# A fused transformer block on eight cores: thirteen query units ahead of attention, halo keys later, one layer norm on GpSimd

## What was changed

Thirteen query units instead of eight run ahead of attention, with banks 6 and 7 in turn. The other 51 all go in halves: the first half of a unit in an even step and the second in the odd step behind it, and ScalarE empties the bank at the head of the next even step. (Before, steps 0 to 10 had a whole unit each, and from step 11 on a unit began in an odd step and ended in an even one.) The keys of the halo are made one or two tiles later in the first stage. The second layer norm of the first three tiles, which falls inside attention, is applied by GpSimd instead of ScalarE. The four loads of the residual near the end are issued one after another, 4 units of the last down projection apart, and later than before.

```diff
     def keys_at(i):
-        if i in (4, 5):
-            return ((0, i - 4),)
-        if i in (6, 7):
-            return ((1, i - 6),)
+        if i == 5:
+            return ((0, 0),)
+        if i == 6:
+            return ((0, 1), (1, 0))
+        if i == 7:
+            return ((1, 1),)
...
+    PRE = 13
+
     def q_bank(n):
-        return 6 + n % 2 if n < 8 else 7
+        return 6 + n % 2 if n < PRE else 7
...
     def q_at(n):
-        if n < 11:
-            return 8 + n, (0, 1)
-        if n < 101:
-            return 19 + (n - 11) // 2, ((n - 11) % 2,)
+        if n < 2 * (64 - PRE):
+            return PRE + n // 2, (n % 2,)
         return None
 
     def q_done(n):
-        if 1 <= n <= 11:
-            return 7 + n
-        if 13 <= n <= 101 and n % 2 == 1:
-            return 19 + (n - 13) // 2
+        if 2 <= n <= 2 * (64 - PRE) and n % 2 == 0:
+            return PRE + (n - 2) // 2
         return None
 
     def q_ready(eng, n):
-        if n < 8 and n % 2 == 0:
+        if n < PRE and n % 2 == 0:
             eng.wait_ge(v_q, n // 2 + 1)
         else:
-            eng.wait_ge(a_q, n // 2 + 1 if n < 8 else n - 3)
+            eng.wait_ge(a_q, n // 2 + 1 if n < PRE else PRE // 2 + n - PRE + 1)
...
         def sink_transpose(it):
             pe.wait_ge(v_sx, 2 * (it + 1))
+            if it == 0:
+                q_ready(pe, PRE - 1)
...
-        for n in range(8):
+        for n in range(PRE):
             q_half(n, 0)
             q_half(n, 1)
...
-            if o_done(n - 2) is not None and o_done(n - 2) % 4 == 3:
-                ln2_apply(o_done(n - 2) // 4)          # ScalarE, in attention
...
                 if G == 3:
-                    act.wait_ge(t_dg, 231 + 33)
                     for tp in range(4):
+                        act.wait_ge(t_dg, 231 + 44 + 4 * tp)
                         b = x1_buf(8 + tp)
...
         for t in range(10):                            # GpSimd
             o_rsqrt(t)
+            if t < O_IN // 4:
+                pool.wait_ge(v_nb, t + 1)
+                if t >= 1:
+                    pool.wait_ge(m_xnt, 32 * t)
+                if t == 0:
+                    pool.wait_ge(m_dsum[0], 32 * (D_ATT // 2))
+                pool.tensor_scalar(xnt, x1t[x1_buf(t)], bag[t % 2][:, 3:4], bag[t % 2][:, 4:5],
+                                   ALU.mult, ALU.add).then_inc(a_xn, 1)
```

More of the change, by code:

```diff
@@ L539, in q_half @@
                 pe.wait_ge(m_wq[s], 16 * wq_uses(head))
-                if n >= 8:
+                if n > PRE:
                     q_ready(pe, n - 1)
@@ L927, in _ @@
         dve.wait_ge(m_mask, 48)
-        for n in range(0, 8, 2):
+        for n in range(0, PRE, 2):
             q_evacuate(n)
@@ L1283, in ln2_apply @@
             act.activation(xnt, x1t[x1_buf(t)], AF.Identity, bias=nb, scale=rs).then_inc(a_xn, 1)
-        for n in range(1, 8, 2):
+        for n in range(1, PRE, 2):
             q_evacuate(n)
```

## What the kernel has to compute

```python
x = x + attention(layernorm(x), wq, wk, wv, wo)      # x is 4 x 4096 x 2048, fp32
x = x + ffn(layernorm(x), gate_w, up_w, down_w, ...) # silu(gate) * up, inner size 5632

def attention(x, ...):   # 16 query heads, 4 key heads, head size 128
    mask = (k <= q) & ((k < 4) | (k >= q - 256 + 1))   # 4 sink keys, window of 256
    scores = q @ k.T / sqrt(128)                       # per head
    return softmax(where(mask, scores, floor)) @ v @ wo.T
```

## Where the time went without the edit

| what | value |
|---|---|
| median of 3 runs | 2377.38 us (2377.09 to 2378.39) |
| the profiled execution | 2377.87 us, span 2376.3 us |
| spans of the 8 cores | 2367.3 to 2376.3 us |
| TensorE busy | 2338.7 us (98%) |
| VectorE busy | 1279.2 us (54%) |
| ScalarE busy | 782.7 us (33%) |
| GpSimd busy | 190.1 us (8%) |
| DMA | mean 145 GB/s |

### Its profile

The page is one execution under the profiler, slowest core; times in us unless marked ns, Lnnn a source line. Parts: engine busy times, 40 slices in busy tenths (PEclk is TensorE's granted clock), DMA queues, the critical chain, the costliest instruction groups (busy, mean ns, idle before and its releaser), DMA issues.

```text
span 2376.3 us, 36466 instructions; the slowest of 8 cores (2367.3 to 2376.3 us)
## 1 busy us (share of the span) xinstructions
PE 2338.7 (98%) x11846; PEld 1107.3 (47%) x11846; DVE 1279.2 (54%) x2466; ACT 782.7 (33%) x1639; POOL 190.1 (8%) x309
## 2 busy tenths in 40 slices
PE   5999999999999999999999999999999999999999
PEld 3544555555444444444444444444444444444444
DVE  5512677778335767676665521265656566561203
ACT  4533788888122332323233000013232333310000
POOL 1100000000000000000000011110000000000101
PEclk9999999999999999999999999999999999999999
DMA  9700565793665889988854579894444444446875
GB/s 223 187 23 14 110 134 128 149 193 108 198 209 169 181 168 183 183 177 171 178 113 89 160 187 233 220 164 84 85 86 88 88 89 89 89 133 169 199 217 143
DMA packets 162773, 345.08 MB, mean 145 GB/s; under 512 B 28952, under 2 KB 68888, under 8 KB 158496
## 3 DMA queue, kind: packets, MB, share of 16 engines
q0 software_dynamic: 45696, 154.42, 38.7%
q1 hardware_dynamic: 114208, 183.09, 24.7%
q10 hardware_dynamic: 2688, 5.24, 0.7%
HBM read 396.97 MB, written 78.12 MB: 200 GB/s over the span
## 4 chain that ended last, share of the span: by engine, by line
PE 94%; DMA 3%; DVE 1%; ACT 1%; issue 1%; SPq 0%; POOL 0%; DVEq 0%; ACTq 0%; POOLq 0%
PE pb L665 44%; PE pb L745 21%; PE pb L561 9%; PE pb L545 8%; PE pb L508 3%; PE pb L495 2%; PE pb L580 1%; PE pb L598 1%; DMA xb<-xo 1%; DMA dring<-dnsums 1%; PE pb L757 1%; DMA wkt_sb<-wkt 1%; PE pb L620 1%; PE pb L617 1%; PE pb L625 1%
## 5 line engine op out<-in xcount | busy, mean ns | idle before, releaser
L665 PE MATMUL pb<-xh,wraw 128*128 128x512 f16 x2816 | 636.7, 379 | 0.4 <-DVE xh L972 0.4
L665 PE MATMUL pb<-xh,wsum 128*128 128x512 f16 x2112 | 484.9, 379 | 0.0
L665 PEld LDWEIGHTS pb<-xh,wraw 128*128 128x128 f16 x2816 | 275.5, 98 | 332.6 <-issue 0.5
L665 PEld LDWEIGHTS pb<-xh,wsum 128*128 128x128 f16 x2112 | 206.7, 98 | 249.2
L745 PE MATMUL pb<-dring,h 128*128 128x512 f16 x1408 | 306.0, 379 | 0.3 <-DMA dring<-dnsums 0.3
L545 PE MATMUL pb<-xg,wqb 128*128 128x512 f16 x1024 | 237.6, 379 | 3.6 <-ACT qao L1232 3.4
L561 PE MATMUL pb<-wot,qao 128*128 128x512 f16 x1024 | 227.7, 380 | 1.2 <-ACT qao L1270 0.8
L745 PEld LDWEIGHTS pb<-dring,h 128*128 128x128 f16 x1408 | 137.7, 98 | 166.6 <-issue 0.7
L745 PE MATMUL pb<-dring,hs 128*128 128x512 f16 x968 | 210.8, 379 | 0.9 <-DMA dring<-dnsums 0.9
L1341 ACT COPY ev<-pb 128x512 f32<-128x512 f32 x88 | 51.7, 587 | 396.4 <-PE pb L665 383.9
L1003 DVE TENSOR_TENSOR ev<-ev,ev 128x512 f32<-128x512 f32 x88 | 60.9, 692 | 206.4 <-ACT ev L1355 206.4
(11 more groups left out here) (137 smaller groups left out, 2476.0 us busy)
## 6 DMA issues: line engine op xcount, KB each, us to landing
dring<-dnsums SPq DMA_DIRECT2D x297, 256.0 KB, 4.2
wraw<-gt POOLq DMA_DIRECT2D x44, 1024.0 KB, 8.8
wraw<-ut POOLq DMA_DIRECT2D x44, 1024.0 KB, 8.5
draw<-dnt POOLq DMA_DIRECT2D x44, 512.0 KB, 10.8
dnsums<-dsum SPq DMA_DIRECT2D x44, 512.0 KB, 9.3
dnsums<-draw SPq DMA_DIRECT2D x44, 384.0 KB, 7.9
xb<-xo SPq DMA_DIRECT2D x32, 512.0 KB, 9.9
x1t<-xo SPq DMA_DIRECT2D x16, 1024.0 KB, 6.7
```

The lines of the kernel that those rows point to most:

```text
L665: i = pe.matmul(ph(bank), lhsT=w[:, c, :], rhs=x[:, :, c, :], start=(first and c == 0), stop=(c == 7), skip_group_check=True)
```

## A guess before measuring

The prediction took TensorE, busy for 98% of the span, to set the time. The late bank's +25 us less 8.5 us of gains made +16.5 us, so 2394 us, range 2372 to 2405.

## Measured

The edit cost 1.6% of the run time.

The changed kernel took 2424.65 us (median of 4 runs, 2397.46 to 2425.45) against 2377.89 us for the kernel before; the ratio is 1.0156, 95% interval 1.0088 to 1.0225. In three of these four runs two or all cores of one die had a low granted TensorE clock (in the profiled one 0.81 from about 57 to about 220 us); where it is absent, the changed kernel takes 2397.46 us here and 2398.5 to 2399.0 us in a later repeat on one chip, and that repeat is 1.0082 (1.0060 to 1.0103) of the kernel before on the same chip, or about +19.5 us.

What follows compares the result with a forecast made beforehand.

Steps and rivals of the forecast that it cites:

- The main cause: In attention, ScalarE frees the query bank some 0.5 us after TensorE wants it, for 50 units: +25 us.
- The forecast's way to the other side: In attention, TensorE's stall lets ScalarE free the bank in time; only the gains stay, about 2369 us; faster by over 0.2%: 0.14.
- The key order: At the first key weights, TensorE's wait goes because other tiles' work comes first: -3.5 us.
- The residual loads: Near the end, the loads lie beside full TensorE work: 0.
- The layer norm on GpSimd: Three long ScalarE instructions go, for under 1 us of TensorE's waits.
- one step without such work instead of two: Before the output projection, one step without filler work goes, with its 1.2 us diagonal wait and some lag: about -1.6 us.
- the forecast's view: Inside attention, TensorE sits idle for well under a microsecond at a time.
- 25 - 3.4 - 1.6 = +20: In attention: +25 us of late bank, -3.4 for present bank waits that go, -1.6 for one step without filler work.
- All credits together: Present bank waits -3.4, wait for first key weights -3.5, one step without filler work about -1.6: 8.5 us.

## Review

### Why the direction was right and the time outside the range

**The main cause, foreseen.** The kernel got slower because ScalarE now empties the query units' PSUM bank too late for TensorE. The forecast said that a query unit now ends in an odd step, that ScalarE empties its bank at the head of the even step, behind the exponentials of the step before, some 0.5 us late, and that this comes back for 50 units: +25 us. Measured: 50 waits, 22.8 us in all against 3.4 before, and attention grew by 24.1 us more than the moved units explain. With the units shifted by one step and everything else of the change kept, the kernel took 2377.3 us, 0.9994 (0.9984 to 1.0004) of the kernel before, instead of 2398.8 where no clock was low. So the cause of this loss is the step in which the bank is emptied, and no other part of the change. The forecast's way to the other side, that the stall lets ScalarE catch up, didn't come: ScalarE did get time (69.1 us idle ahead of its copies of the attention output, 18.7 before), but ahead of the values product and not where the bank is emptied, so the delay came back in every unit.

**The step that failed: the sum had no term for TensorE's clock; this put the measured median, 2424.65 us, outside the range that ended at 2405.** It took the clock of the kernel before, 0.998 to 1.000 on every core, for granted. In the profiled run two cores of a die ran at a granted clock of 0.81 from 57 to 220 us and came to their first score 29 us later than the rest. Nothing points to the change as its cause: three undisturbed runs of a later repeat took 2398.5 to 2399.0 us, the unchanged kernel had a low clock on some cores in nine of 23 runs beside it, and kernels with the new key order, the only thing that differs before 57 us, had one in 8 of 27 runs against 10 of 27 with the old order. In its first runs the changed kernel had it three times of four and the kernel before in none of four; why that was so, and what lowers the clock, stays open.

**The key order was priced at -3.5 us and gave nothing that can be measured.** That sum took the longest wait of one core as a gain at the end. The wait did go. The query matmuls started 2.8 us earlier in the mean with that part alone, and 1.1 us later (174.4 against 173.3) when it alone was taken out of the changed kernel, which took the same time without it. The kernel before with that part alone took 0.9998 (0.9987 to 1.0010) of its time: the core that ended last then waited 3.1 us for output weights and 3.3 us for streamed down weights; before, the same core had waited 1.6 us for down weights and not for output weights. On that core, time won ahead of a transfer turned into a wait for it.

**The residual loads were priced at 0 and seem to give about a microsecond, up to 3 on some cores.** Before, the four loads of 256 KB were issued within 2 us of each other and took 8.6 to 20.3 us to land (core 6), and TensorE waited there for the down weights:

```profile
L1388 ACTq DMA_DIRECT2D fin_x<-out x4: 382/536/702, 2292.6 to 2294.3; - x4
...
DMA to landing us min/median/max: 8.6/15.3/20.3
...
2317.64 2.53 PE L745 MATMUL pb<-dring,hs 128*128 128x512 f16 x11 [2.24 <-DMA dring<-dnsums]
```

In the repeat of the changed kernel they are spread over 21 us and land in 4.9 to 8.8 us on core 0 (shown), and no wait for down weights is left on any core:

```profile
L1388 ACTq DMA_DIRECT2D fin_x<-out x4: 334/344/382, 2337.0 to 2357.7; - x4
...
DMA to landing us min/median/max: 4.9/5.4/8.8
```

From the first down matmul to the end the cores need 1067.1 to 1070.1 us before and 1067.0 to 1067.4 in the repeat. In the two profiled kernels with the loads together, four cores of eight each wait for down weights beside them (0.9 to 2.6 us before, 2.2 to 3.8 with the later keys alone); in the four profiled executions with the loads apart, no core does. The loads were never moved alone, so the link is read from the traces and not shown by an experiment.

**The layer norm on GpSimd was priced at less than 1 us of gain; it traded one wait for another.** The waits of the values product for ScalarE's copies fell from 1.6 to 0.9 us, and the output projection now waits 1.7 us for VectorE instead of 0.2; GpSimd holds VectorE up (below). Between the last query unit and the first output projection unit the change leaves one step without such work instead of two; this was priced at -1.6. The wait for the diagonal there, 1.2 us (the exception to the forecast's view that TensorE idles well under a microsecond at a time in attention), did go; against it, five of the eight cores of the repeat wait 0.3 to 2.5 us for the output weights.

In sum, where no clock is low: +16.5 forecast, about +19.5 measured for the slowest core (+20.9 in the mean of the cores' spans). Inside attention the forecast was 25 - 3.4 - 1.6 = +20 and the mean came to +24.1. Two sizes were off there: the stall costs 0.60 us from half to half in the mean, about +30 over 50 units where +25 was taken, and part of that comes back, as the distances from an even to the next odd step lost 4.0 to 4.7 us in all; the last 1 to 2 us, in the steps at either end of attention, are not traced. Outside attention -3.5 was forecast and -3.2 measured: 2.3 of it ahead of the first query matmul, where the key order acts but where two executions with the same order also differ by over 1 us, and 0.9 at the end, where nothing was forecast. All credits together were put at 8.5 us; with the stall taken away, the rest of the change gave 1.4 us (0.9994, and not clear of the noise), in a kernel that pays 2.2 us for two late units of its own.

### What to carry to other kernels

When a bank is handed between two engines once per period, price the hand-over at the exact place in both orders: how far the emptying engine is behind at that point, and what the filling engine has to do in between. A shift of one step, with the same instructions, was worth 20.7 us of the 394 that attention took, while the emptying engine had about 1 us idle in each period. A gain on one core's wait ahead of a later transfer is best counted as zero until the later wait has been looked at, on the core that ends last.

### What the hardware showed unexpectedly

A VectorE instruction on two numbers per partition took 1.44 us instead of 0.16 while GpSimd scaled a 128x2048 tile (changed kernel, core 3; VectorE's timeline, and GpSimd's row ahead of it):

```profile
559.63 2.54 POOL L1654 TENSOR_SCALAR xnt<-x1t,bag 128x2048 f16<-128x2048 f32 x1 [1.25 <-DVE bag L925]
...
560.41 0.43 DVE L860 COPY_PREDICATED pb<-tri,pb 128x256 f32<-128x256 uint16 x1 [0.16 <-PE pb L580]
560.75 1.44 DVE L873 TENSOR_SCALAR stats<-stats 128x2 f32<-128x2 f32 x1
562.29 0.17 DVE L875 RECIPROCAL stats<-stats 128x2 f32<-128x2 f32 x1
562.39 0.70 DVE L868 TENSOR_REDUCE stats<-pb 128x2 f32<-128x520 f32 x1
```

It ends at 562.19, just when GpSimd does (559.63 + 2.54 = 562.17), and the copy ahead of it, which works in PSUM, was not slowed. TensorE then waited 0.68 us for the addition that stands behind it. The same thing happened beside the second of the three tiles that GpSimd scales (1.44 us from 584.07, GpSimd 582.93 to 585.49). The Trainium skill, "SBUF — State Buffer", section "Who interferes with whom", says that VectorE shares one pair of SBUF ports with GpSimd, that some instructions, `tensor_scalar` among them, can take it, and that whichever comes second is blocked until the other's instruction is done; the trace agrees, with 1.44 us for 0.16.

The low clock, too, was not expected in this form: cores 0 and 1 ran at 0.81 for about 160 us while cores 2 and 3 of the same die, with the same program, stayed at 1.00.
